# Moving two output products and the scaling of the values in a gated delta-rule attention kernel

## The chip, the cores and the metric

The kernel runs on one core of a Trainium2 chip. The metric is device time in microseconds. Engine names: PE is TensorE (PEld its weight loads), DVE is VectorE, ACT is ScalarE, POOL is GpSimd, SP is SyncE, whose queue issues most of the DMAs.

## The reference

`x` has 4 sequences of 2048 tokens of 256 numbers. The output is `x + attention(xn) + experts(xn)`, where `xn` is the layer norm of `x`. The experts are a top-2 choice of 8 small networks. The attention is a gated delta rule with 8 heads, keys of 128 and values of 64:

```
q, k, v = silu(conv4(xn @ Wq)), silu(conv4(xn @ Wk)), silu(conv4(xn @ Wv))   # causal convolution, 4 taps
q, k = l2norm(q) / sqrt(128), l2norm(k)
for each token t and head:
    S = S * exp(g_t);  u = (v_t - k_t S) * beta_t;  S = S + k_t^T u;  o_t = q_t S
o = rmsnorm(o) * norm_w * silu(xn @ Wg)
attention = o @ Wo
```

## The kernel before, in words

The program has three parts. The first, to about 350 us, normalises and routes; the second, to about 880 us, runs the experts; the third is the attention with the final sum, `attention` in the code. The change touches only the third.

**Tiling.** The four sequences are four lanes of 32 partitions. A chunk is 32 tokens of each of the lanes, so 128 rows; a group is 4 chunks (`GROUP`), and there are 16 groups. Inside a chunk the recurrence is turned into products with a 32x32 triangular inverse; from chunk to chunk the state `S` is carried, so chunks run strictly one after the other.

**Stages.** `sweep` (L897) writes out, for every engine, `first()` and then `scan(m, parity, m + 1)` for each group. A scan goes through the 4 chunks of group m and, in the gaps, makes the key part (column pairs 0 to 3 and part of 4) of group f = m + 1. `after_keys(f, ...)` follows, between two scans: it makes the values (pairs 4 and 5) and queries (pairs 6 to 9) of f, turns the keys to rows, multiplies keys by keys, forms the triangular inverse on DVE (`invert`, L1434) and finishes the last chunks of group m.

A **pair** of projected columns passes four steps: projection on PE (`project`, L955, product at L973), `tap3` on ACT (L1222; tails at L1228, a scaled copy at L1230), six multiply-adds and a head correction on DVE (`taps`, L1382; L1392 and L1398), `silu` on ACT (L1233; L1243). The scaled copies go to two alternating buffers. For the queries `squares` (L1247) and `norms` (L991) follow.

**Order.** Each engine runs a hand-written order, and the engines meet at counted semaphores; `wait(engine, name, count)` is L821. On DVE `invert` is a chain of 69 short steps, each waiting for the one before; after each step it takes one or two pieces of other work from the generator `others` (L1547): outputs 2 and 3 of group m, the taps of pairs 4 to 9, the four `values`, the first `read` and `residual` of the next scan.

**Values.** PE turns each chunk's values to rows in PSUM (`values`, L1030; L1038). DVE multiplies them by a power of the key norm for each token and head (`values`, L1420; one operation of 128x512 at L1425) into `vr`. The residual (L1484) reads `vr`.

**Outputs.** For chunk c PE turns the gated result (`turn`, L1110), ACT copies it to `oT` (`turn`, L1296; L1300), PE multiplies by `wo` (`out`, L1121; 4 matmuls at L1127, shown as 8 passes) into the bank `pE`, DVE adds the result to the residual row `xr` (`out`, L1531; L1535), and SP stores it (`store`, L928). Outputs 0 and 1 of a group are made in its own scan, in chunks 2 and 3, between the key read and the solve; outputs 2 and 3 at the start of `after_keys`. `load_rows` (L921) of the next group waits until all four are stored. The bank `pE` is the odd half of `pS`, which the state products (L1095) also write.

**A chunk of the scan**: PE reads the state with the keys (L1056); DVE scales it (L1477) and forms the residual (L1484); PE applies the inverse (`solve`, L1071; L1079); ACT spreads the result (L1293); PE makes the state products (L1095) and DVE adds them (L1492); PE and ACT also read the state with the queries (L1067, L1280, the latter 8 activations of 128x64 from PSUM).

**At the end of `after_keys`** PE makes the query-by-key products (L1026), which wait for the last silu, then gate product 3 (L987). Only when that is done is the next block of columns loaded (`load_columns`, L909; L912); projection 0 of the next group and then the solve of chunk 0 follow on PE. `gather` (L1662) on POOL fetches the expert rows of the group with 8 indirect DMAs, and starts when the stretch between the scans begins.

## Time and profile before

| | |
|---|---|
| median of 3 runs | 2941.7 us (2938.32 to 2942.73) |
| the profiled execution | 2933.21 us |
| its span in the trace | 2931.6 us |
| mean granted clock of TensorE | 0.957 |
| busy: PE, PEld | 2322.2 us (79%), 1682.8 us (57%) |
| busy: DVE | 2039.1 us (70%) |
| busy: ACT | 1250.7 us (43%) |
| busy: POOL | 1151.7 us (39%) |

Busy shares are of the whole span; the three parts of the program have different limits. The granted clock is a share of 2.4 GHz: 1.00 is that level and 0.50 is 1.2 GHz. A line number in a row is a line of the code above. Idle time in square brackets is what the engine stood still before the row, and what ended it; "issue" is nothing that the profile shows, "remote" a release whose sender the profile does not tell.

### The profile page before, as it was taken

The numbers are of one execution on the slowest core, as the hardware profiler recorded it, in microseconds if no ns is written. First come the engines' busy times: TensorE is split into PE (matmuls) and PEld (weight loads), VectorE is DVE, ScalarE is ACT, GpSimd is POOL, SyncE is SP. The second block draws the span as 40 slices with busy tenths as digits, with TensorE's granted clock in tenths as the row PEclk, the third lists the DMA queues.
The fourth block names the chain that finished last, engine by engine and source line by source line (L and its number), as shares of the span: only waits on it lengthen the run. The fifth ranks groups of instructions, "written<-read, shape, count | busy, mean of one in ns | idle before, by whom it ended". The sixth has DMA issues, their size and how long they took to land. (4 is left out here: it accounts for less than half of the span.)

```text
span 2931.6 us, 93096 instructions
## 1 busy us (share of the span) xinstructions
PE 2322.2 (79%) x36510; PEld 1682.8 (57%) x36542; DVE 2039.1 (70%) x3917; ACT 1250.7 (43%) x3095; POOL 1151.7 (39%) x1143
## 2 busy tenths in 40 slices
PE   3344199999996788797887879788797977879786
PEld 3333189999993456464554646556464554646545
DVE  4332522323235888888889888988888888888885
ACT  0000034444344455455544455555454544555443
POOL 3443434444443244252433435234252433435333
PEclk9999899999998999999999999999998999999998
DMA  4333522222221010101101011010100101011010
GB/s 137 107 114 130 176 76 73 71 72 72 72 70 32 18 30 16 36 10 32 31 13 38 6 36 31 13 29 16 36 24 18 31 13 38 6 36 31 13 29 10
DMA packets 105639, 135.01 MB, mean 46 GB/s; under 512 B 39360, under 2 KB 78816, under 8 KB 105056
## 3 DMA queue, kind: packets, MB, share of 16 engines
q0 software_dynamic: 23552, 61.38, 6.8%
q1 hardware_dynamic: 62448, 40.55, 5.4%
q10 hardware_dynamic: 19312, 28.33, 2.7%
q8 instruction: 254, 4.16, 0.6%
q14 instruction: 73, 0.60, 0.1%
HBM read 76.18 MB, written 54.00 MB: 44 GB/s over the span
## 5 line engine op out<-in xcount | busy, mean ns | idle before, releaser
L1392 DVE SCALAR_TENSOR_TENSOR att_cv<-att_psA,att_cw,att_cv 128x508 f32<-128x508 f32 (+2 forms) x660 | 459.6, 734 | 72.2 <-ACT att_cv L1230 72.0
L973 PE MATMUL att_psA<-att_xt,att_wqkv 128*128 128x512 f32 x880 | 425.2, 628 | 67.3 <-DMA att_xt<-xn_cols 46.2
L1691 POOL TENSOR_TENSOR att_Sd<-att_S,att_mst 128x1024 f32<-128x1024 f32 x128 | 243.4, 1902 | 537.8 <-DVE att_S L1492 537.8
L973 PEld LDWEIGHTS att_psA<-att_xt,att_wqkv 128*128 128x128 f32 x880 | 167.4, 201 | 266.8 <-issue 197.7
L1095 PE MATMUL att_psS<-att_W,att_ktok 128*128 128x128 f32 x2048 | 257.1, 279 | 35.0 <-ACT att_W L1293 27.0
L1095 PEld LDWEIGHTS att_psS<-att_W,att_ktok 128*128 128x128 f32 x2048 | 241.3, 193 | 50.4 <-ACT att_W L1293 33.6
L734 PE MATMUL moe_psHT<-moe_xT,moe_w1s 128*128 128x128 f32 x2176 | 268.7, 277 | 0.0
L744 PE MATMUL moe_psY<-moe_w,moe_hT 128*128 x1088 | 257.8, 380 | 0.0
L734 PEld LDWEIGHTS moe_psHT<-moe_xT,moe_w1s 128*128 128x128 f32 x2176 | 257.1, 194 | 0.2
L1678 POOL TENSOR_TENSOR att_qg<-tri_q,att_mst 128x512 f32<-128x512 f32 x32 | 34.9, 1091 | 554.8 <-DMA att_mst<-token_stats 546.8
L701 DVE TENSOR_TENSOR moe_y<-moe_psY,moe_b2b 128x256 f32<-128x256 f32 x136 | 57.8, 425 | 271.5 <-PE moe_psY L744 161.3
L675 ACT ACTIVATE moe_hT<-moe_psHT,moe_b1T 128x128 f32<-128x128 f32 x544 | 155.1, 368 | 202.3 <-PE moe_psHT L734 202.3
L1392 DVE SCALAR_TENSOR_TENSOR att_cv<-att_psC,att_cw,att_cv 128x508 f32<-128x508 f32 (+2 forms) x300 | 212.2, 732 | 26.5 <-ACT att_cv L1230 13.2
L1293 ACT ACTIVATE att_W<-att_psC 32x512 f32<-32x512 f32 x256 | 150.3, 587 | 157.9 <-PE att_psC L1079 154.8
L744 PEld LDWEIGHTS moe_psY<-moe_w,moe_hT 128*128 128x128 f32 x1088 | 196.9, 191 | 21.3
L638 POOL DMA_DIRECT2D expert_out<-moe_y x136 | 105.3, 774 | 231.6 <-DVE moe_y L701 217.3
L1492 DVE TENSOR_TENSOR att_S<-att_psS,att_Sd 128x1024 f32<-128x1024 f32 x128 | 155.9, 1218 | 52.0 <-PE att_psS L1095 52.0
L973 PE MATMUL att_psC<-att_xt,att_wqkv 128*128 128x512 f32 x400 | 185.0, 606 | 6.5 <-DVE att_cv L1398 5.8
L693 DVE COPY moe_w1s<-moe_w 128x1024 f32 x136 | 94.4, 694 | 119.0 <-issue 106.4
L1465 DVE TENSOR_TENSOR att_lanes<-att_lanes,att_lane_t 128x30 f32<-128x30 f32 (+14 forms) x480 | 157.3, 328 | 8.2
L632 POOL DMA_INDIRECT moe_xt<-xn_rows,moe_ids x136 | 132.1, 971 | 78.4 <-issue 40.5
L1463 DVE TENSOR_TENSOR att_lane_t<-att_lanes 128x30 f32<-128x30 f32 (+14 forms) x480 | 156.5, 326 | 8.0 <-issue 0.2
(243 smaller groups left out, 4456.2 us busy)
## 6 DMA issues: line engine op xcount, KB each, us to landing
expert_out<-moe_y POOLq DMA_DIRECT2D x136, 128.0 KB
route_x_in<-in_L_attn_x_dram SPq DMA_DIRECT2D x64, 128.0 KB, 3.9
xn_rows<-route_xn ACTq DMA_DIRECT2D x16, 512.0 KB, 3.8
xn_cols<-route_xnT ACTq DMA_DIRECT2D x16, 512.0 KB, 3.1
moe_w<-in_L_ffn_W_dram ACTq DMA_DIRECT2D x2, 4096.0 KB, 30.1
att_xt<-xn_cols SPq DMA_DIRECT2D x16, 512.0 KB, 4.3
att_xr<-in_L_attn_x_dram SPq DMA_DIRECT2D x64, 128.0 KB
out_dram<-att_xr SPq DMA_DIRECT2D x256, 32.0 KB, 1.7
```

Of the source, the lines that this page charges most:

```text
L632: pool.indirect_dma_start(xt[:, par], None, xn_d[:, :], bass.IndirectOffsetOnAxis(ap=ids[:, par, 0:1], axis=0)).then_inc(x_loaded[par], 16)
L675: last = nc.scalar.activation(hT[:, par, c], psHT[par][:, c * P:(c + 1) * P], ACT.Relu, bias=b1T[:, bass.ds(e * HC + c, 1)])
L734: last = nc.tensor.matmul(psHT[par][:, c * P:(c + 1) * P], w1s[:, par, d, c * P:(c + 1) * P], xT[:, par, d], start=(d == 0), stop=(d == DC ...
L744: last = nc.tensor.matmul(psY[par][:, 0:D], hT[:, par, c], w2[:, bass.ds(e, 1), c].rearrange("p o n -> p (o n)"), start=(c == 0), stop=(c ...
L973: last = MM(pair_bank(m, j)[:, h, :], wqkv[:, c, (2 * j + h) * P:(2 * j + h + 1) * P], xt[:, c, :], start=(c == 0), stop=(c == DC - 1))
L1095: last = MM(pS[:, h // 4, 2 * DV * (h % 4):2 * DV * (h % 4) + 2 * DV], ktok[:, c % 2, h, :], W[:, h, 2 * two:2 * two + 2, :], start=True, ...
L1293: last = A(W[r, :, l, :], heads(pC[r, 0, :]), ACT.Copy)
L1392: V.scalar_tensor_tensor(out=late, in0=by_lane(src[:, h, :])[:, :, 0:LT - d], scalar=cw[:, 2 * j + h, TAPS - 1 - d:TAPS - d], in1=late, op ...
L1463: link(V.tensor_tensor(tmp, lanes[:, j + 1:32, j:j + 1].to_broadcast([P, 31 - j, j]), lanes[:, j:j + 1, 0:j].to_broadcast([P, 31 - j, j]), ...
L1465: link(V.tensor_tensor(lanes[:, j + 1:32, 0:j], lanes[:, j + 1:32, 0:j], tmp, op=ALU.add))
L1492: V.tensor_tensor(new, pS[:, :, :].rearrange("p b (h l v) -> p (b h) l v", l=2, v=DV), old, op=ALU.add).then_inc(s["s_done" if two else "s ...
L1691: G.tensor_tensor(new, old, bc(mst[:, par, c, 4 + 2 * two:6 + 2 * two, :], 3, DV), op=ALU.mult).then_inc(s["sd_done" if two else "sd_half" ...
```

## The change

The four scalings of the values by DVE (one operation of 128x512 each) become 8 activations of 128x64 each on ACT, one per head, placed among the steps of pairs 7 to 9. PE makes outputs 0 and 1 of group m no longer in chunks 2 and 3 of the scan but in `after_keys`, after the values of f are turned, and into another bank (`pB`, which the key turns use); DVE adds them after the taps of pair 9. Projection 9 moves ahead of the turning of values 2 and 3. In the last group, with no `after_keys`, both are made in chunk 3. `oT` gets three buffers, so that chunks 0 and 1 are kept. The order of the outputs becomes 2, 3, 0, 1 (`outs_made`), for the stores of SP too. The scaled key read and the squares of the output share one buffer, the mask `negb` is kept once and broadcast, and `ctmp` is smaller. Lines that stand between those shown are left out.

```diff
@@ -768,12 +768,12 @@
         wqkv, wg, wo, cw, nw, params = (loaded_params[n] for n in ("wqkv", "wg", "wo", "cw", "nw", "loaded"))
-        identb = sb("identb", [P, P], BF16); negb = sb("negb", [P, HU, CT], BF16)
+        identb = sb("identb", [P, P], BF16); negb = sb("negb", [P, CT], BF16)
         half = sb("half", [P, U]); mhalf = sb("mhalf", [P, H])
...
         kT = sb("kT", [P, 2, H, GT]); qT = sb("qT", [P, H, GT]); vc = sb("vc", [P, VC, GT]); cv = sb("cv", [P, 2, 2, GT]); sq = sb("sq", [P, 2, GT])
-        tails = sb("tails", [P, QKV, LANES, 3]); corr = sb("corr", [P, QKV, LANES, 3]); ctmp = sb("ctmp", [P, QKV, LANES, 3])
+        tails = sb("tails", [P, QKV, LANES, 3]); corr = sb("corr", [P, QKV, LANES, 3]); ctmp = sb("ctmp", [P, QKV, LANES, 2])
         gate = sb("gate", [P, GROUP, HV])
@@ -783,11 +783,11 @@
         S = sb("S", [P, LANES, HV]); Sd = sb("Sd", [P, LANES, HV])
-        passing = sb("passing", [P, 2, HV]); ks, osq = passing[:, 0], passing[:, 1]
+        ks = sb("ks", [P, HV])[:, :]; osq = ks
         R = sb("R", [P, HV]); W = sb("W", [P, H, LANES, DV])
...
         ss = sb("ss", [P, H]); f1 = sb("f1", [P, H]); fo = sb("fo", [P, H])
-        oT = sb("oT", [P, VC, P]); yb = sb("yb", [P, GROUP, 2, D]); xr = sb("xr", [P, GROUP, D])
+        oT = sb("oT", [P, 3, VC, P]); yb = sb("yb", [P, GROUP, 2, D]); xr = sb("xr", [P, GROUP, D])
@@ -799,8 +799,8 @@
                       "ks_ready s_read w_ready aw_ready sup_ready otr_ready wo_ready",
-            "scalar": "tap3_done tails_done silu_done sq_ready gate_done dec_done ktok_done w_spread t2_done oT_done",
-            "vector": "tap taps_done norm_read nq_done nk_done kk_used qk_used vr_done elim "
+            "scalar": "tap3_done tails_done silu_done sq_ready gate_done dec_done ktok_done w_spread t2_done oT_done vr_done",
+            "vector": "tap taps_done norm_read nq_done nk_done kk_used qk_used elim "
                       "ks_scaled r_done o_sum s_half s_done ss_done o2_done o3_done acc1_done acc2_done fin_done",
@@ -890,6 +890,14 @@
+        def out_bank(c):
+
+            return pE[:, 0:D] if c >= 2 else pB[:, 0, D * c:D * c + D]
+
+        def outs_made(m, c):
+
+            return GROUP * m + (c if m == NG - 1 else (c + 2) % GROUP) + 1
+
         def units(cp):
@@ -926,7 +934,7 @@
             def store(m, c):
-                wait(sp, "fin_done", GROUP * m + c + 1)
+                wait(sp, "fin_done", outs_made(m, c))
                 for l in range(LANES):
@@ -939,7 +947,7 @@
                     load_stats(f, 1 - par)
-                for c in range(GROUP):
+                for c in range(GROUP) if f is None else (2, 3, 0, 1):
                     store(m, c)
@@ -977,7 +985,7 @@
                 elif c == 1:
-                    wait(pe, "fin_done", GROUP * m)
+                    wait(pe, "fin_done", GROUP * m - 2)
                 elif c == 2:
@@ -1006,7 +1014,7 @@
                 MM(pB[:, 1, :], tri_gt[:, :], qg[:, :, :, :], start=True, stop=False)
-                MM(pB[:, 1, :], identb[:, :], negb[:, :, :], start=False, stop=True).then_inc(s["dexp_ready"], 1)
+                MM(pB[:, 1, :], identb[:, :], bc(negb[:, :], 1, HU), start=False, stop=True).then_inc(s["dexp_ready"], 1)
@@ -1086,7 +1094,8 @@
                     wait(pe, "ktok_done", 2 * n + 2)
-                    wait(pe, "fin_done", n - 1 if c else n)
+                    if c == 0:
+                        wait(pe, "fin_done", n)
                     wait(pe, "s_done", n)
@@ -1121,10 +1130,13 @@
                 wait(pe, "oT_done", n + 1)
-                wait(pe, "s_done", n + (2 if c + 1 < GROUP else 1))
-                wait(pe, "fin_done", n)
+                if c >= 2:
+                    wait(pe, "s_done", GROUP * (m + 1))
+                    wait(pe, "fin_done", outs_made(m, c) - 1)
+                else:
+                    wait(pe, "ktok_done", 2 * GROUP * (m + 1) + (4 if m < NG - 1 else 0))
                 for j in range(VC):
-                    last = MM(pE[:, 0:D], oT[:, j, :], wo[:, j, :], start=(j == 0), stop=(j == VC - 1))
+                    last = MM(out_bank(c), oT[:, min(c, 2), j, :], wo[:, j, :], start=(j == 0), stop=(j == VC - 1))
                 last.then_inc(s["wo_ready"], 1)
@@ -1149,9 +1161,12 @@
                 norms(f, 0)
+                project(f, 9)
                 values(f, 2)
                 values(f, 3)
-                project(f, 9)
+                if m is not None:
+                    out(m, 0)
+                    out(m, 1)
                 norms(f, 1)
@@ -1177,8 +1192,9 @@
                         read_keys(m, par, c)
-                    if c >= 2:
-                        out(m, c - 2)
+                    if not more and c == 3:
+                        out(m, 0)
+                        out(m, 1)
                     if c == 0:
@@ -1271,6 +1287,17 @@
+            def values(m, c):
+
+                n = GROUP * m + c
+                wait(act, "vtr_ready", n + 1)
+                wait(act, "knorm_done", m + 1)
+                wait(act, "r_done", GROUP * m)
+                for h in range(H):
+                    cols = slice(DV * h, DV * h + DV)
+                    last = A(vr[:, c, cols], token_bank(c)[:, cols], ACT.Copy, scale=knorm[:, c * H + h:c * H + h + 1])
+                last.then_inc(s["vr_done"], 1)
+
             def read(m, par, c):
@@ -1296,8 +1323,11 @@
                 wait(act, "otr_ready", n + 1)
-                wait(act, "wo_ready", n)
-                A(oT[:, :, :], turned(c).rearrange("p (j n) -> p j n", j=VC), ACT.Copy).then_inc(s["oT_done"], 1)
+                if c == 3:
+                    wait(act, "wo_ready", outs_made(m, 2))
+                else:
+                    wait(act, "wo_ready", outs_made(m - 1, 3 if c == 2 else c))
+                A(oT[:, min(c, 2), :, :], turned(c).rearrange("p (j n) -> p j n", j=VC), ACT.Copy).then_inc(s["oT_done"], 1)
@@ -1317,11 +1347,15 @@
                 tokens(f, par, 1, 1)
+                values(f, 0)
                 silu(f, par, 7)
                 squares(f, par, 7)
+                values(f, 1)
                 tap3(f, par, 9)
+                values(f, 2)
                 silu(f, par, 8)
                 squares(f, par, 8)
+                values(f, 3)
                 silu_gate(f, 2)
@@ -1376,7 +1410,7 @@
             V = nc.vector
-            V.tensor_scalar(negb[:, :, :], bc(tri_q[:, :], 1, HU), -1.0, -NEG, ALU.add, ALU.mult).then_inc(masks, 1)
+            V.tensor_scalar(negb[:, :], tri_q[:, :], -1.0, -NEG, ALU.add, ALU.mult).then_inc(masks, 1)
             V.tensor_scalar(wo[:, :, :], wo[:, :, :], nw[:, 0:1], DV ** 0.5, ALU.mult, ALU.mult).then_inc(masks, 1)
@@ -1416,13 +1450,6 @@
                 V.tensor_tensor(at, pS[:, cp, :].rearrange("p (u n) -> p u n", u=HU), at, op=ALU.mult).then_inc(s["qk_used"], 1)
-
-            def values(m, c):
-                n = GROUP * m + c
-                wait(dve, "vtr_ready", n + 1)
-                wait(dve, "knorm_done", m + 1)
-                wait(dve, "r_done", GROUP * m)
-                V.tensor_tensor(heads(vr[:, c, :]), heads(token_bank(c)), bc(knorm[:, c * H:(c + 1) * H], 2, DV), op=ALU.mult).then_inc(s["vr_done"], 1)
@@ -1531,8 +1558,8 @@
                 wait(dve, "acc2_done", n + 1)
-                wait(dve, "wo_ready", n + 1)
-                V.tensor_tensor(xr[:, c, :], pE[:, 0:D], xr[:, c, :], op=ALU.add).then_inc(s["fin_done"], 1)
+                wait(dve, "wo_ready", outs_made(m, max(c, 1)))
+                V.tensor_tensor(xr[:, c, :], out_bank(c), xr[:, c, :], op=ALU.add).then_inc(s["fin_done"], 1)
@@ -1554,14 +1581,13 @@
                         yield from taps(f, par, j)
-                    for c in (0, 1):
-                        values(f, c)
+                    yield from taps(f, par, 8)
+                    yield from taps(f, par, 9)
+                    if m is not None:
+                        out(m, 0)
                         yield
-                    yield from taps(f, par, 8)
-                    for c in (2, 3):
-                        values(f, c)
+                        out(m, 1)
                         yield
-                    yield from taps(f, par, 9)
                     read(f, par, 0)
@@ -1580,8 +1606,9 @@
                         residual(m, c)
-                    if c >= 2:
-                        out(m, c - 2)
+                    if not more and c == 3:
+                        out(m, 0)
+                        out(m, 1)
                     fill = taps(f, 1 - par, c) if more else iter(())
...
                         queries(m, par, 0)
```

## Rows read from the trace of the kernel before

**Rows 1.** Busy time by stretch: scan, between the scans, query products with gate 3.

```profile
core 0: us, PE busy (x) PEld busy (x) DVE busy (x) ACT busy (x) POOL busy (x), PEclk, DMA share, GB/s
1867.15:1928.05 60.90, 55.48 (x1266) 41.91 (x1267) 52.37 (x70) 36.41 (x87) 31.43 (x27) 1.00 0.03 7
1928.05:1990.10 62.05, 48.77 (x725) 26.11 (x712) 56.76 (x126) 27.35 (x62) 17.22 (x17) 0.92 0.15 42
...
1974.80:1982.30 7.50, 6.59 (x272) 4.10 (x272) 6.92 (x19) 1.03 (x1) 0.00 (x0) 0.55 0.02 4
```

**Rows 2.** Waits of PE, 1200 to 2800 us: total us, times, longest us.

```profile
PE att_psS L1026 <- ACT att_qT L1243: 55.6, 13, 5.0
...
PE att_psC L1079 <- DVE att_Y L1467: 1.0, 1, 1.0
```

**Rows 3.** Timeline of DVE between the scans: start us, us, what.

```profile
1959.65 1.28 DVE L1425 TENSOR_TENSOR att_vr<-att_psS,att_knorm 128x512 f32<-128x512 f32 x2
...
1987.38 1.95 DVE L1467 STREAM_TRANSPOSE att_Y<-att_lanes 128x1024 f32<-128x1024 f32 x1
```

**Rows 4.** Timeline of ACT, the same stretch.

```profile
1950.03 0.60 ACT L1255 ACTIVATE att_gate<-att_psS 128x512 f32<-128x512 f32 x1 [2.86 <-remote]
...
1952.93 0.19 ACT L1228 ACTIVATE att_tails<-att_psA 128x24 f32<-128x24 f32 x1 [1.27 <-remote]
...
1958.55 1.15 ACT L1271 ACTIVATE att_ktok<-att_psB,att_mst 128x128 f32<-128x128 f32 x4
...
1966.83 0.19 ACT L1228 ACTIVATE att_tails<-att_psA 128x24 f32<-128x24 f32 x1 [5.01 <-PE att_psA L973]
1966.92 1.26 ACT L1230 ACTIVATE att_cv<-att_psA,att_cw 128x512 f32<-128x512 f32 x2
...
1973.59 1.15 ACT L1243 ACTIVATE att_qT<-att_cv 128x512 f32<-128x512 f32 x2 [2.80 <-DVE att_cv L1398]
...
1984.35 1.74 ACT L1280 ACTIVATE att_t<-att_psC,att_mst 128x64 f32<-128x64 f32 x8 [1.36 <-PE att_psC L1067]
```

**Rows 5.** Timeline of PE, the same stretch.

```profile
1926.64 1.57 PE L1016 MATMUL att_psA<-att_kT 128*32 128x32 f32 x161
1930.00 1.02 PE L1016 MATMUL att_psA<-att_kT 128*32 128x32 f32 x95 [1.79 <-issue]
...
1936.91 1.97 PE L1127 MATMUL att_psS<-att_wo,att_oT 128*128 128x256 f32 x8
1938.81 1.92 PE L987 MATMUL att_psS<-att_wg,att_xt 128*32 128x512 f32 x16
...
1974.80 2.35 PE L1026 MATMUL att_psS<-att_qT,att_kT 128*32 128x32 f32 x159 [3.79 <-ACT att_qT L1243]
...
1979.37 2.95 PE L987 MATMUL att_psC<-att_wg,att_xt 128*32 128x512 f32 x16
...
1986.47 3.70 PE L973 MATMUL att_psA<-att_xt,att_wqkv 128*128 128x512 f32 x8 [1.72 <-DMA att_xt<-xn_cols]
1990.10 1.10 PE L1079 MATMUL att_psC<-att_R,att_Y 32*32 32x64 f32 x64
```

**Rows 6.** Timelines of DVE and PE, the end of another such stretch.

```profile
2237.76 1.91 DVE L1467 STREAM_TRANSPOSE att_Y<-att_lanes 128x1024 f32<-128x1024 f32 x1
...
2239.65 5.40 PE L973 MATMUL att_psA<-att_xt,att_wqkv 128*128 128x512 f32 x8 [2.38 <-DMA att_xt<-xn_cols]
```

**Rows 7.** Timelines of DVE and PE in chunk 3 of the next scan.

```profile
2036.50 0.69 DVE L1484 TENSOR_TENSOR att_R<-att_vr,att_passing 128x512 f32<-128x512 f32 x1
2037.74 0.42 DVE L1535 TENSOR_TENSOR att_xr<-att_psS,att_xr 128x256 f32<-128x256 f32 x1 [0.55 <-PE att_psS L1127]
...
2037.56 1.10 PE L1079 MATMUL att_psC<-att_R,att_Y 32*32 32x64 f32 x64
```

**Rows 8.** Timeline of ACT at gate 1 and pair 7, two other groups.

```profile
2698.61 0.60 ACT L1255 ACTIVATE att_gate<-att_psS 128x512 f32<-128x512 f32 x1
...
2702.21 0.19 ACT L1228 ACTIVATE att_tails<-att_psA 128x24 f32<-128x24 f32 x1 [1.97 <-PE att_psA L973]
...
957.37 1.14 ACT L1271 ACTIVATE att_ktok<-att_psB,att_mst 128x128 f32<-128x128 f32 x4 [1.62 <-remote]
```

## The prediction

> **What bounds the kernel now.** I read the page first: VectorE (DVE) is busy 70% of the span (table above). That average mixes three programs, so the next view is the attention part, which repeats 16 groups of four chunks, each group with two stretches. In the **scan** (1867.15 to 1928.05) TensorE is busy 55.48 of 60.90 us and DVE 52.37. **Between the scans** (1928.05 to 1990.10) DVE is busy 56.76 of 62.05 us, TensorE 48.77, ScalarE only 27.35 [rows 1]. So DVE looks like the bound there, and both halves of the change take work from it or bring work to it.
>
> The third view, the waits of TensorE, says something else. The first solve of the next scan (L1079) needs the inverse (L1467) from DVE, and in 13 groups waited for it once, for 1.0 us; the query products L1026 waited 13 times for ScalarE's last silu, 55.6 us in all [rows 2]. In the group I follow, the inverse is done at 1987.38 + 1.95 = 1989.33, but the solve starts at 1990.10 [rows 3, 5], 0.77 later. In another group the inverse is done at 2237.76 + 1.91 = 2239.67, and only then projection 0 starts and takes 5.40: the solve is 5.30 later [rows 6]. Over the 15 groups followed by another scan the gap runs from 0.15 to 5.30, 1.86 in the mean. What ends last is a chain: taps of pair 9, silu (1973.59), query products (1974.80), gate product 3 (1979.37 to 1982.32), load of the next columns, projection 0 (1986.47 to 1990.17), solve [rows 4, 5]. DVE is only just behind it. A gain needs both shortened.
>
> One more thing in that chain: TensorE idles 3.79 us before the query products [rows 5], and from 1974.80 to 1982.30 its granted clock is 0.55, nearly all of it at the lower level, 1.2 GHz [rows 1].
>
> **The change, part by part.** Times are those of this group.
>
> *Values off DVE.* Four L1425 go; two together take 1.28 [rows 3]: 2.56 us less DVE work.
>
> *Values on ScalarE.* Each becomes 8 activations of 128x64 out of PSUM, 32 a group. The same form is L1280: 8 in 1.74 [rows 4], so 4 x 1.74 = 7.0 us. ScalarE has idle time, but not everywhere: from pair 7 (1952.93) it runs without a break until 1966.83 - 5.01 = 1961.82 [rows 4], and the first two values are put right there. My ledger: tokens end at 1959.7, values 0 at 1961.45, silu and square of pair 7 (2.1, they end at 1961.8 now) at 1963.55, values 1 at 1965.3, copy of pair 9 (1.35) at 1966.65, against 1968.18 now [rows 4]. TensorE has projection 9 ready by 1963.3: its 3.7 us [rows 5] start when the taps of pair 7 end, since it no longer stands behind values 2 and 3. DVE goes from pair 7 (done by 1959.65, rows 3) straight to the taps of pair 8 and is through by 1965.4, elimination steps included. It then waits for ScalarE, about 1.2 us. Pair 9 takes from 1968.18 to 1973.55, 5.4, and ends at 1972.0 instead.
>
> *Two outputs between the scans, DVE side.* L1535 takes 0.42 alone [rows 7], about 0.35 in a row: 0.7 more. DVE in all: -2.56 + 0.7 + 1.2 = -0.66; the inverse is done at 1988.67.
>
> *Two outputs, TensorE side.* A product is 8 matmul passes, 1.97 us [rows 5], so 3.9. They stand behind values 3, which needs ScalarE's values 1 (1965.3): outputs 1965.9 to 1969.8, a norm and the key read to 1971.5, gate product 2 (1.92, rows 5) to 1973.4. ScalarE takes that gate (0.6) before the last silu, so the silu starts at 1973.95 instead of 1973.59: the earlier end of pair 9 is lost, and the chain starts 0.36 **later**. Values 2 and 3 and pair 8's silu and square end at 1972.3 and fit before it.
>
> *What the filling gives back.* The 3.79 us of idle TensorE shrink to about 1.2. If it then stays at 2.4 GHz, the queries cost what the key products, the same 256 matmuls, cost at full clock, 1926.64 to 1931.02 = 4.4, and gate 3 costs 1.92 for 2.95 [rows 5]: 6.3 for 7.5 here. Over the groups this stretch lasts 7.9 in the mean: 1.6 saved, and 0.3 more where projection 0 is slow, as in 5.40 for 3.70 [rows 5, 6]. No row shows it at full clock after a short idle, so I bound it: the chain moves by +0.36 (nothing saved) or by -1.5 (all of it). I take the second, because the clock is 1.00 throughout the scan, where the gaps are short [rows 1]. The chain then ends 1.86 - 1.5 = about 0.4 after the old end of the inverse; groups differ and the later of chain and inverse counts, so I say 0.6 for 1.86: **1.26 a group**.
>
> A rule speaks against moving a multiply to ScalarE. Row first: 8 activations in 1.74, 0.22 each [rows 4]. The Trainium skill, ScalarE: Activation LUTs, section Rules for kernel authors, gives multiplies to VectorE and budgets about 0.3 us an activation plus 0.83 ns an element. By it the 32 would cost an estimated 11.3 us; the trace does not agree, its row is two thirds of that.
>
> *The scan.* In chunk 3 the output product stands between the key read and the solve: the solve starts at 2037.56, the residual it needs was done at 2037.19 [rows 7]. Without the product about 0.26 earlier, and the rest of the chunk follows, since there DVE waits for the state products; its own 0.55 wait and 0.42 for the output [rows 7] vanish under that wait. In chunk 2 the residual is later than the product: nothing. 0.26 a group. The last scan gets both products in chunk 3: 3.9 us where the residual covers 3.1, so 0.8 lost once, with DVE idle anyway.
>
> *Queues.* SP now stores in the order 2, 3, 0, 1, and the load of the next residual rows waits for those stores: from the start of the stretch it moves to about 1978, its data done by about 1982, when the column load is issued (gate 3's end, now 1982.32). Its reader is the scan's expert rows, long after. If they do meet, the column load is late by up to a microsecond. POOL's gather stays. Gate product 1 waits for two outputs less, both long done. The shared buffer for scaled keys and squares, the broadcast mask and the smaller scratch add no instruction: nothing, within 0.1 us a group either way.
>
> Sum: 15 x (1.26 + 0.26) - 0.8 = 22 us less. The profiled execution took 2933.21 (span 2931.6), the median of the runs 2941.7, 8.5 above it; 22 off the median is 2919.7, say **2920**. A difference of 0.2%, 5.9 us, is about what a measurement of this kernel can tell from none.
>
> **Rivals.**
> *No gain at the clock.* The idle time only moves, for instance to the wait of values 3 for ScalarE (to 1965.3), and the queries stay at the lower level. Then +0.36 - 0.26 = +0.1 a group, 1.5 + 0.8 us in all: 2944. For it: DVE's relief hardly counts, since the chain ends last. Against: 3.9 us of work where TensorE idles. Chance 0.22; a change that reaches nothing on the path is this case too.
> *The outputs hold the gate (slower).* The last silu is already held by gate product 2, so whatever lengthens values 1, values 3 or the outputs reaches the solve in full. If the two outputs ran wholly at 1.2 GHz they would cost 3.9 more; half of that, 1.9 a group, makes 15 x (1.9 + 0.1) + 0.8 = +31: 2973. For it: the clock falls in this stretch now. It decides from 0.5 us of extra up. Chance 0.13.
> *ScalarE dearer.* If an activation of values costs what one of L1271's costs, 4 in 1.15 = 0.29 [rows 4], the four values take 2.2 more, all before the last silu: 15 x (2.2 + 0.1) + 0.8 = +35, 2977. The same shape in L1280 speaks against: 0.03. By the rule of the Trainium skill cited above it would be an estimated 4.3 more a group, 3006.
> *The rows leave the gather.* Between the scans ScalarE stands still 2.86 us before gate 1 and 1.27 before pair 7 [rows 4], 4.13 together, while gather and row load move data at once. In the group at 2698 it did not wait for that gate, and 1.97 before pair 7 [rows 8]. If the row load is the cause, 15 x 2.2 = 33 more: 2887. Against: in the first group the gather ran with no row load, and ScalarE still waited, 1.62 in one place alone [rows 8]. Chance 0.12.
>
> **How the numbers follow.** Forecast 0.50, rivals 0.22, 0.13, 0.03, 0.12. Faster by over 0.2%: forecast and gather case, 0.62 less a little for a forecast at its lower bound: 0.60. Same: 0.23. Slower: 0.17. The forecast's own range is 2905 to 2934. The range for 8 in 10 takes in no gain and part of both outer cases: 2892 to 2957.
>
> **What would show it.** Right: no L1425 on DVE, 8 x 0.22 in its place on ScalarE; the granted clock near 1.0 in queries and gate 3; the solve within 0.6 us of the inverse in most groups; a DVE wait of about 1.2 us before pair 9; scans 0.26 shorter; the row load near the column load. Wrong: the lower clock under the outputs or still under the queries; a solve as late after the inverse as now; a column load held by the row load; a group under 120 us, which would mean that the stall at gate 1 is gone.

## The result, and the profile after

The changed kernel is **slower**: 2960.11 us (median of 10 runs) against 2939.02 for the kernel before on the same chip, a ratio of 1.0078, 95% interval [1.0057, 1.0099]. The forecast was 2920, 0.7% less than before. The tables below are read from one profiled execution of each kernel; those two are 29.2 us apart, the medians 21.1.

The page first (its span, and from part 1 the share of each engine):

```profile
span 2960.8 us, 93575 instructions
...
PE 2329.7 (79%) x36541; PEld 1696.6 (57%) x36542; DVE 2006.8 (68%) x3853; ACT 1354.4 (46%) x3607; POOL 1152.5 (39%) x1143
```

The work moved as the diff says: DVE has 32 us less than in the table of before, ACT 104 more (forecast: 16 x 7.0 = 112), TensorE 7.5 more. So the time went into waits or into slower work. I split both traces at the last state addition of each scan (L1492 before, L1519 now) and at the solve of the next chunk 0, and averaged over the groups (the stretch between the scans begins 4.3 us earlier by this split than in rows 1):

| us, mean of one group | before | changed |
|---|---|---|
| between the scans, to the solve (15) | 67.66 | 68.43 |
| scans 0 to 14, from the solve | 57.20 | 57.96 |
| last scan | 53.83 | 56.05 |
| half clock (1.2 GHz) between the scans | 11.4 | 7.1 |
| half clock in chunk 2, scans 0 to 14 | 0 | 2.7 |
| end of the inverse to the solve | 1.77 | 2.04 |

With the first solve 2.5 us later (993.1, now 995.6), this makes 15 x 0.77 + 15 x 0.76 + 2.2 + 2.5 = 27.7 of the 29.2 us between the two spans. The 2.5 can't be laid to the change: over the traces of all kernels here the first solve lies between 990.2 and 997.2, in no order with their edits. Half of the rest lies in the scan, where I had forecast a gain.

**The scan.** In both kernels chunk 2 lasts 15.87 us from state addition to state addition when nothing disturbs it. After the change it lasts 17.3 to 17.5 in ten scans of 15 and 19.4 in one, and these eleven are exactly the scans with a part of chunk 2 at the lower clock. In the kernel before chunk 2 was longer too in three scans (16.6 to 17.9), but never at the lower clock. Over the 15 scans the mean of chunk 2 goes from 16.17 to 17.17. TensorE in chunk 2 of scan 2, changed kernel (start us, us; in brackets what it stood still before the row):

```profile
1279.51 1.10 PE L1064 MATMUL att_psC<-att_S,att_kT 128*32 128x64 f32 x64
1282.91 1.09 PE L1087 MATMUL att_psC<-att_R,att_Y 32*32 32x64 f32 x64 [2.30 <-issue]
1283.93 1.57 PE L1075 MATMUL att_psC<-att_S,att_qT 128*32 128x64 f32 x64
1285.44 1.12 PE L1053 MATMUL att_psB<-ident,att_kT 128*128 128x128 f32 x4
1286.34 2.65 PE L1104 MATMUL att_psS<-att_W,att_ktok 128*128 128x128 f32 x16
```

The same stretch of the kernel before:

```profile
1270.97 1.10 PE L1056 MATMUL att_psC<-att_S,att_kT 128*32 128x64 f32 x64
1272.00 1.99 PE L1127 MATMUL att_psS<-att_wo,att_oT 128*128 128x256 f32 x8
1274.41 1.10 PE L1079 MATMUL att_psC<-att_R,att_Y 32*32 32x64 f32 x64 [0.42 <-issue]
1275.43 1.10 PE L1067 MATMUL att_psC<-att_S,att_qT 128*32 128x64 f32 x64
1276.47 0.66 PE L1045 MATMUL att_psB<-ident,att_kT 128*128 128x128 f32 x4
1276.96 1.95 PE L1095 MATMUL att_psS<-att_W,att_ktok 128*128 128x128 f32 x16
```

From key read to solve it takes 3.40 and 3.44 us: the residual decides, as forecast. But the output product that stood there filled the wait. Without it TensorE idles 2.30 us, and behind the solve the same rows are longer: 1.57 for 1.10, 1.12 for 0.66, 2.65 for 1.95. The busy time by stretch, changed kernel, up to the solve and behind it:

```profile
core 0: us, PE busy (x) PEld busy (x) DVE busy (x) ACT busy (x) POOL busy (x), PEclk, DMA share, GB/s
1279.51:1283.00 3.49, 1.19 (x71) 1.06 (x74) 2.52 (x4) 1.35 (x3) 2.75 (x2) 1.00 0.02 5
1283.00:1289.10 6.10, 6.10 (x160) 5.72 (x163) 3.78 (x7) 4.79 (x16) 0.00 (x0) 0.72 0.02 4
```

And the kernel before:

```profile
1270.97:1274.40 3.43, 3.02 (x73) 2.39 (x73) 2.49 (x4) 1.34 (x3) 2.79 (x2) 1.00 0.02 5
1274.40:1280.30 5.90, 5.89 (x216) 5.50 (x217) 5.37 (x8) 4.66 (x15) 0.04 (x1) 1.00 0.10 25
```

The granted clock is 0.72 behind the idle time, a part of it at 1.2 GHz, where it was 1.00. DVE waits for the state products behind it; the kernel before first, where this wait was 0.37, then the changed one:

```profile
1278.95 1.23 DVE L1492 TENSOR_TENSOR att_S<-att_psS,att_Sd 128x1024 f32<-128x1024 f32 x1 [0.37 <-PE att_psS L1095]
```

```profile
1289.03 1.23 DVE L1519 TENSOR_TENSOR att_S<-att_psS,att_Sd 128x1024 f32<-128x1024 f32 x1 [2.29 <-PE att_psS L1104]
```

The waits of TensorE from 1000 to 2860 us (total, times, longest), beside [rows 2]; a line of the kernel before first, then the changed one:

```profile
PE att_psC L1079 <- issue: 32.0, 30, 1.8
```

```profile
PE att_psC L1087 <- issue: 84.6, 45, 2.3
PE att_psA L981 <- DMA att_xt<-xn_cols: 35.8, 14, 4.0
...
PE att_psS L1034 <- ACT att_qT L1259: 19.0, 14, 1.4
```

The wait for the last silu shrank as meant, to 19.0 from 63.2 in the same 1860 us (55.6 in the shorter window of rows 2). The wait ahead of the solves grew by 52.6: 2.30 - 0.38 in chunk 2 and 1.59 in chunk 3, where no product is left either.

**Between the scans.** The group that ends with the solve at 2008.91. Busy time of the query products with gate 3 (columns as above):

```profile
1991.84:1999.00 7.16, 4.40 (x272) 2.85 (x272) 6.61 (x18) 1.16 (x2) 0.00 (x0) 1.00 0.25 68
```

ACT and DVE around pair 9:

```profile
1977.08 1.79 ACT L1298 ACTIVATE att_vr<-att_psS,att_knorm 128x64 f32<-128x64 f32 x8
...
1980.91 1.73 ACT L1298 ACTIVATE att_vr<-att_psS,att_knorm 128x64 f32<-128x64 f32 x8
...
1990.61 1.18 ACT L1259 ACTIVATE att_qT<-att_cv 128x512 f32<-128x512 f32 x2
```

```profile
1983.91 0.75 DVE L1426 SCALAR_TENSOR_TENSOR att_cv<-att_psA,att_cw,att_cv 128x508 f32<-128x508 f32 x1 [1.48 <-ACT att_cv L1246]
...
1989.66 0.42 DVE L1562 TENSOR_TENSOR att_xr<-att_psB,att_xr 128x256 f32<-128x256 f32 x1
...
2004.82 1.94 DVE L1494 STREAM_TRANSPOSE att_Y<-att_lanes 128x1024 f32<-128x1024 f32 x1
```

TensorE, and the queue of SP:

```profile
1983.25 3.62 PE L1139 MATMUL att_psB<-att_wo,att_oT 128*128 128x256 f32 x16
...
1991.84 1.65 PE L1034 MATMUL att_psS<-att_qT,att_kT 128*32 128x32 f32 x159 [1.35 <-ACT att_qT L1259]
1996.09 1.00 PE L1034 MATMUL att_psS<-att_qT,att_kT 128*32 128x32 f32 x95 [2.60 <-issue]
...
1996.94 1.90 PE L995 MATMUL att_psC<-att_wg,att_xt 128*32 128x512 f32 x14
...
2003.58 5.40 PE L981 MATMUL att_psA<-att_xt,att_wqkv 128*128 128x512 f32 x8 [2.29 <-DMA att_xt<-xn_cols]
2008.91 1.10 PE L1087 MATMUL att_psC<-att_R,att_Y 32*32 32x64 f32 x64
```

```profile
1996.36 2.72 SPq L934 DMA_DIRECT2D att_xr<-in_L_attn_x_dram  x4
1999.17 0.55 SPq L920 DMA_DIRECT2D att_xt<-xn_cols  x1
```

Beside [rows 1, 5]: the idle time before the queries shrank from 3.79 to 1.35, and the clock is 1.00 where it was 0.55, as forecast. But the query products stop for 2.60 us on their own ("issue"), so from first to last they take 5.25 us. Gate 3 takes 1.90 for 2.95. Then the clock falls in the next hole, the wait for the columns, and projection 0 takes 5.40. The row load stands directly ahead of the column load. (The means over all groups are in the section on why the prediction was wrong; they are less clear than this group.)

### The profile page after: what moved, and what is told of

Same layout as the page of the kernel before. It is cut to its first block and busy times, and to the rows that moved or that the text cites. A ratio compares the mean times of both kernels' runs of the same rounds, so it can differ in the third digit from the quotient of the medians.

```text
span 2960.8 us, 93575 instructions
## 1 busy us (share of the span) xinstructions
PE 2329.7 (79%) x36541; PEld 1696.6 (57%) x36542; DVE 2006.8 (68%) x3853; ACT 1354.4 (46%) x3607; POOL 1152.5 (39%) x1143
## 5 line engine op out<-in xcount | busy, mean ns | idle before, releaser
L981 PE MATMUL att_psA<-att_xt,att_wqkv 128*128 128x512 f32 x880 | 434.5, 640 | 87.0 <-DMA att_xt<-xn_cols 50.6
L1104 PE MATMUL att_psS<-att_W,att_ktok 128*128 128x128 f32 x2048 | 263.5, 283 | 33.2 <-ACT att_W L1320 27.0
L1104 PEld LDWEIGHTS att_psS<-att_W,att_ktok 128*128 128x128 f32 x2048 | 248.7, 197 | 46.4 <-ACT att_W L1320 32.0
L1519 DVE TENSOR_TENSOR att_S<-att_psS,att_Sd 128x1024 f32<-128x1024 f32 x128 | 156.0, 1218 | 84.0 <-PE att_psS L1104 84.0
L744 PEld LDWEIGHTS moe_psY<-moe_w,moe_hT 128*128 128x128 f32 x1088 | 196.4, 190 | 21.1
L1492 DVE TENSOR_TENSOR att_lanes<-att_lanes,att_lane_t 128x30 f32<-128x30 f32 (+14 forms) x480 | 157.1, 327 | 8.3
```

Of the source, the lines that this page charges most:

```text
L744: last = nc.tensor.matmul(psY[par][:, 0:D], hT[:, par, c], w2[:, bass.ds(e, 1), c].rearrange("p o n -> p (o n)"), start=(c == 0), stop=(c ...
L981: last = MM(pair_bank(m, j)[:, h, :], wqkv[:, c, (2 * j + h) * P:(2 * j + h + 1) * P], xt[:, c, :], start=(c == 0), stop=(c == DC - 1))
L1104: last = MM(pS[:, h // 4, 2 * DV * (h % 4):2 * DV * (h % 4) + 2 * DV], ktok[:, c % 2, h, :], W[:, h, 2 * two:2 * two + 2, :], start=True, ...
L1492: link(V.tensor_tensor(lanes[:, j + 1:32, 0:j], lanes[:, j + 1:32, 0:j], tmp, op=ALU.add))
L1519: V.tensor_tensor(new, pS[:, :, :].rearrange("p b (h l v) -> p (b h) l v", l=2, v=DV), old, op=ALU.add).then_inc(s["s_done" if two else "s ...
```

## The experiments

Every kernel was timed in five rounds beside the kernel before; ratios are to that kernel. Its own median was 2939 for the first four experiments and 2929 to 2931 for the others, so kernels are compared by their ratios. When two ratios are compared, the doubt of the difference is the two half intervals, added as squares. The diffs are shortened, and the comments in them are added.

**Either half alone.** Values back on DVE, outputs moved as in the change (`outs_only`):

```diff
-                values(f, 0)       # four of them, on ACT
+                    for c in (0, 1):   # on DVE, and (2, 3) after pair 8, as before
+                        values(f, c)
```

> The changed kernel with the values scaled by VectorE again, so only the two output products are moved. Clock theory (the product that left chunk 2 of the scan leaves TensorE idle there for 2.3 us before the solve, and its granted clock falls afterwards): most groups show half clock in chunk 2, whose state is then done 17.4 us after the last in place of 15.9, about +1.0 a group in the mean; chunk 3 is 0.28 shorter; between the scans VectorE has 0.7 more and TensorE's queries start after a shorter idle. In all about +13 us against the kernel before, 2952. Rival theory (the values on ScalarE cause the loss): no half clock in chunk 2, and 2939.

Measured: 2975.63, **1.0146** [1.0118, 1.0173]. And the kernel before with the values on ACT and projection 9 ahead of values 2 and 3 (`values_only`):

> The kernel before with the values on ScalarE and projection 9 ahead of values 2 and 3, the output products left in the scan. Clock theory: no half clock in any chunk of the 15 scans with filling, chunk 2 at 15.87 in nearly all groups; between the scans the last silu is no longer held by a gate product behind two outputs and starts about 0.7 us earlier than in the kernel before, so about -8 us, 2931. Rival theory (ScalarE, now without a break from pair 7 to pair 9, holds the chain): the last silu starts 0.5 us or more later than before, +8 us or more, 2947.

Measured: 2932.62, **0.9985** [0.9963, 1.0007]. So the outputs are the loss, and the values are no part of it. `values_only` came as the clock theory had it (2931); `outs_only` lost about three times the 13 us that the theory gave it, so the clock in chunk 2 is not all that the outputs cost. The halves don't add up: their product would be 1.0131, and the change costs 1.0078. In `outs_only` chunk 2 ran partly at the lower clock in 8 of 15 scans; in `values_only` in none. There the queries end 0.9 us earlier than in the kernel before and the solve follows the inverse by 0.84 instead of 1.77; the inverse itself came at 66.0 for 65.9.

**Is it the idle time in chunk 2?** The changed kernel with four matmuls of the same size in the place of the output product; their result is not used (`fill_chunk2`). The same with 32 columns in place of 256: as many instructions and weight loads, less work in the array (`pad_chunk2`).

```diff
                         read_keys(m, par, c)
+                    if more and c == 2:
+                        for j in range(VC):
+                            MM(pE[:, 0:D], ident[:, :], wo[:, j, 0:D], start=(j == 0), stop=(j == VC - 1))
```

> The changed kernel with four matmuls of 128x256 put where the output product stood in chunk 2 (result unused, overwritten by the state product). Clock theory: no half clock in chunk 2, its state done 15.87 us after the last in nearly all groups instead of 17.4 in 11 of 15: -15 us against the changed kernel, 2945. If the clock has nothing to do with it and the position of the instructions in TensorE's stream decides, -15 as well, but then the same for the four narrow matmuls of pad_chunk2.

> As fill_chunk2, with the same number of matmuls at the same place but 32 columns wide, so that TensorE's idle time is nearly as long as in the changed kernel. Clock theory: half clock in chunk 2 of most groups, nothing gained against the changed kernel, 2957 to 2960. Supply theory (number and position of TensorE's instructions decide): the stalls go, 2945.

Measured: 2950.46, **1.0047** [1.0023, 1.0070], and 2964.52, **1.0099** [1.0071, 1.0127]. TensorE in chunk 2 of one scan with the fill:

```profile
1271.33 1.99 PE L1197 MATMUL att_psS<-att_wo,ident 128*128 128x256 f32 x8
1273.70 1.10 PE L1087 MATMUL att_psC<-att_R,att_Y 32*32 32x64 f32 x64 [0.38 <-issue]
1274.73 1.10 PE L1075 MATMUL att_psC<-att_S,att_qT 128*32 128x64 f32 x64
1275.76 0.66 PE L1053 MATMUL att_psB<-ident,att_kT 128*128 128x128 f32 x4
1276.25 1.95 PE L1104 MATMUL att_psS<-att_W,att_ktok 128*128 128x128 f32 x16
```

And with the pad:

```profile
1534.08 1.08 PE L1197 MATMUL att_psS<-att_wo,ident 128*128 128x32 f32 x8
1536.45 1.09 PE L1087 MATMUL att_psC<-att_R,att_Y 32*32 32x64 f32 x64 [1.29 <-issue]
1537.48 1.86 PE L1075 MATMUL att_psC<-att_S,att_qT 128*32 128x64 f32 x64
1539.27 1.12 PE L1053 MATMUL att_psB<-ident,att_kT 128*128 128x128 f32 x4
1540.18 2.36 PE L1104 MATMUL att_psS<-att_W,att_ktok 128*128 128x128 f32 x16
```

With two microseconds of idle work the rows behind are back at 1.10, 0.66 and 1.95, the lower clock is left in one scan of 15 (pad: 9, change: 11), and the mean scan falls from 57.96 to 56.75, below the 57.20 of before. By the ratios it is worth 0.31% or some 9 us, a difference with a doubt of 0.32%; the profiled spans are 18.6 apart. The fill against the pad is 0.52%, with a doubt of 0.37%, so the theory that it was the number of instructions in flight falls. Two more pairs below differ by the same fill alone, and both are clear of noise: `columns_first` and `fill_columns_first`, 1.0068 and 1.0027 (0.41%, doubt 0.28%), and `outs_late` and `fill_outs_late`, 1.0095 and 1.0037 (0.58%, doubt 0.30%). In their traces the lower clock is in chunk 2 of 7 and 11 scans without the fill and of none with it. Together they show the clock as the cause of the loss in the scan, and put it at 0.3 to 0.6%.

**The queue of SP.** The row load behind the column load, in `outs_only` (`outs_columns_first`), in the change (`columns_first`), and in the filled kernel (`fill_columns_first`):

```diff
-                load_rows(m)
                 if f is not None:
                     load_columns(f)
                     load_stats(f, 1 - par)
+                load_rows(m)
```

> outs_only with one change in SP's order: the load of the next columns stands ahead of the load of the residual rows. Queue theory (the two late stores and the row load, now right ahead of the column load in one queue, delay it): from the end of gate product 3 to the solve 8.6 us as in the kernel before, where outs_only shows 10.3; about -1.7 a group, -26 us against outs_only, 2950. Rival theory (the outputs hurt between the scans only through TensorE and its clock): nothing gained, 2973 to 2976.

> The changed kernel with the same change in SP's order. Queue theory: from the end of gate product 3 to the solve 9.3 us in the changed kernel, 8.6 here; -0.5 to -0.8 a group, 2950. Rival theory: nothing gained, 2960.

> Both repairs on the changed kernel: the filling product in chunk 2 and the columns loaded first. If clock and queue together are the whole loss, 2943 or less, the level of the kernel before or a little under; if a third cost is left in the stretch between the scans, 2950 as in fill_chunk2.

Measured: 2962.86, **1.0105** [1.0083, 1.0127] (`outs_only` 1.0146); 2953.02, **1.0068** [1.0045, 1.0090] (change 1.0078); 2935.65, **1.0027** [1.0010, 1.0044] (`fill_chunk2` 1.0047). In `outs_only` the column load is issued up to 3.9 us after the end of gate product 3 (0.90 in the mean), in the change up to 0.8 (0.29), in the kernel before 0.1. The first pair differs by 0.41%, with a doubt of 0.35%: about 12 us where the queue theory had 26. In the change itself (0.10%) and in the filled kernel (0.20%) the gain can't be told from none.

The trace of `columns_first` goes against the theory: from the end of gate 3 to the solve it takes 9.9 us, where the theory had 8.6 and the change has 9.4. The columns are issued 0.1 after gate 3 there, but from issue to landing they take 5.05 us, in the change 4.65, in the kernel before 4.43. In the six kernels here with the columns first it is 4.8 to 5.1. So the order takes away the wait in the queue, and the load itself takes longer with the row load issued right behind it, where the kernel before had its row load 39 us earlier. That the two loads get in each other's way is a guess; no run moves the row load away.

**A smaller move.** Values on ACT, columns first, output 0 left in chunk 2 and only output 1 moved, so that only chunk 3 loses its product (`one_moved`):

```diff
-                    out(m, 0)
                     out(m, 1)      # between the scans
+                    if c == 2:     # in the scan, as before
+                        out(m, 0)
```

> Values on ScalarE, columns loaded first, output 0 left in chunk 2 of the scan (a real product in the gap) and only output 1 moved between the scans. Both theories: no half clock in chunk 2 (15.87), chunk 3 at 15.10 instead of 15.38, between the scans at least as short as in values_only; 4 us less than values_only, 2928, faster than both kernels. If a product between the scans costs even so, 2933 or more.

Measured: 2927.25, **0.9985** [0.9971, 0.9999]. TensorE idles before the solve of chunk 3 then, but only in one scan of 15 was the clock low in that chunk. It is the one kernel whose interval lies below 1, and barely. The forecast of 4 us less than `values_only` missed: that kernel has the same 0.9985 with no output moved, so moving output 1 is worth nothing that can be measured.

**Do the outputs hold the gate?** Outputs 0 and 1 behind gate 2 instead of ahead of it, in `columns_first` (`outs_late`) and in `fill_columns_first` (`fill_outs_late`):

```diff
-                    out(m, 0)
-                    out(m, 1)
                 norms(f, 1)
                 read_keys(f, par, 0)
                 project_gate(f, 2)
+                    out(m, 0)      # both only where m is not None
+                    out(m, 1)
```

> The changed kernel with the column load issued ahead of the row load (as columns_first, 1.0068), and outputs 0 and 1 made behind gate product 2 instead of ahead of it, so that gate 2 and with it the last silu no longer wait for them. Theory A (the outputs hold the gate, and the silu is late by it, 0.5 us a group in the trace against 0.36 forecast): silu and query products 0.5 to 1.0 earlier, ratio 0.998 to 1.003 with the scan's lower clock left, 2.3 to 2.7 us a scan. Theory B (the silu hangs on the taps of pair 9, which ScalarE's 7 us of values delay, not on the outputs): the same ratio as columns_first, 1.005 to 1.009.

> The same with the four matmuls of fill_chunk2 in chunk 2 of the scan (as fill_columns_first, 1.0027). Theory A: 0.994 to 0.999, since the clock in the scan and the late silu are both gone. Theory B: 1.001 to 1.004.

Measured: 2955.59, **1.0095** [1.0074, 1.0117], and 2940.17, **1.0037** [1.0016, 1.0058]. Both miss theory A. In `outs_late` the last silu does start earlier, 49.2 us after the stretch begins for 50.7 in `columns_first`, and the query products end at 55.4 for 56.8. The solve follows only 0.9 earlier and the inverse comes 0.5 later. In the filled pair the silu starts at 49.2 for 49.4, the inverse comes 1.9 later, and the solve 0.9 later. Neither gained anything that can be measured. So the hold is seen in one pair of traces and is worth nothing in time there.

**What the clock is worth at the queries.** The kernel before, with idle matmuls where TensorE waits for the last silu: six in the kernel before (`fill_before_queries`), four in `values_only` (`values_fill_queries`).

```diff
                 norms(f, 2)
+                wait(pe, "vr_done", GROUP * (f + 1))
+                for j in range(6):
+                    MM(pE[:, 0:D], ident[:, :], wo[:, j % VC, 0:D], start=True, stop=True)
                 queries(f, par, 0)
```

> The kernel before, with six idle matmuls of 128x256 (about 2.9 us) ahead of the query products, where TensorE stands still 4.2 us in the mean; nothing else is changed. Forecast's theory (filling this idle time keeps the clock at 2.4 GHz through queries and gate 3, 1.3 to 1.6 us a group): 16 to 24 us less, ratio 0.992 to 0.995, with the query products at about 4.4 and gate 3 at 1.9. Rival (the query products take 4.9 with short stops of the engine's own at either level, and only gate 3 gains, 0.5 to 0.6 us, part of it then waits for the inverse): 3 to 8 us less, 0.997 to 0.999. Second rival (the fill holds the queries where the idle time is short): 1.000 to 1.003.

> The kernel with the values on ScalarE alone (values_only, 0.9985) and four idle matmuls of 128x256 (about 1.9 us) ahead of the query products, where TensorE stands still 2.5 us in the mean there; the outputs stay in the scan. Theory (the two add up: DVE has 1.3 to 2.6 us less to do, so that the chain's gain at gate 3 is not waited away by the inverse): the start of the solve 0.5 to 0.8 us a group earlier than in values_only, ratio 0.994 to 0.997. Rival (the inverse or the column load takes the place of the chain): same as values_only, 0.997 to 1.000.

Measured: 2925.70, **0.9989** [0.9972, 1.0006], and 2925.00, **0.9983** [0.9963, 1.0003], where each time the rival had put it; neither can be told from no change. The query products (L1026) and gates 2 and 3 (L987 into `psC`), 1000 to 2860 us (busy, mean ns | idle before), first in the kernel before:

```profile
L987 PE MATMUL att_psC<-att_wg,att_xt 128*32 128x512 f32 x480 | 71.0, 698 | 1.8 <-issue 1.8
...
L1026 PE MATMUL att_psS<-att_qT,att_kT 128*32 128x32 f32 x3840 | 56.1, 237 | 82.7 <-ACT att_qT L1243 63.2 <-issue 19.5
```

and with the fill:

```profile
L987 PE MATMUL att_psC<-att_wg,att_xt 128*32 128x512 f32 x480 | 61.9, 621 | 1.3 <-issue 1.3
...
L1026 PE MATMUL att_psS<-att_qT,att_kT 128*32 128x32 f32 x3840 | 40.7, 200 | 46.2 <-issue 29.3 <-ACT att_qT L1246 17.0
```

The clock comes back: half clock between the scans falls from 11.4 to 6.4 us a group. The busy time of the query products falls by 15.4 us, but 9.8 of that returns as stops of their own. Of L987 only gate 3 became shorter, by 9.1 (gate 2 takes 28.5 in both). That is 14.7 us in 15 groups, 1.0 each, where the forecast had 1.6; and the solve starts 0.5 earlier.

## Why the prediction was wrong

The forecast was 22 us less, and the traces show 27.7 more up to the end of the last scan. Of these 49.7 us, 15 x 2.03 lie between the scans (-1.26 forecast, +0.77 measured), 15 x 1.02 in the scan (-0.26 and +0.76), 1.4 in the last scan, and 2.5 ahead of the first solve. So two steps failed.

**The step that failed in the scan** is "In chunk 2 the residual is later than the product: nothing." Measured: 1.00 us more a scan in chunk 2. I priced the chunk by its wait alone and never asked what the idle time does to the clock, although I did so two paragraphs above for the stretch between the scans. There the second bound was taken "because the clock is 1.00 throughout the scan, where the gaps are short"; but the scan had that clock with its output products in the gaps, and the change takes them out.

**The step that failed between the scans** is the second bound in "What the filling gives back": the chain was to end 1.5 us earlier, +0.36 for a later silu and 1.9 saved behind it. Measured, from the start of the stretch to the solve: the last silu starts 0.56 later (50.09, now 50.65), query products with gate 3 take 0.59 less (7.76, now 7.17), and from the end of gate 3 to the solve it takes 0.77 more (8.60, now 9.38).

*The saving at the queries* was mis-sized, 1.6 for 0.59. The clock did come back; the query products last 4.9 for 5.0 us and gate 3 2.3 for 2.8. The full-clock price of 4.4 was read from key products that already held an "issue" stop of 1.79 [rows 5]; in the queries at full clock that stop was 2.60 in the group shown. Two means of the prediction are also a little high: the stretch of queries and gate 3 lasted 7.76 before and not 7.9, and the solve followed the inverse by 1.77 and not 1.86.

*The end of the chain* was to gain 0.3 at projection 0. In the 14 groups with a column load, projection 0 starts 0.4 later after gate 3, and it takes over 4.5 us in 8 groups, before in 4: 0.46 more in the mean. Half of the first is the row load ahead in the queue (0.2; the forecast's "late by up to a microsecond" was right, 0.8 at most), half a longer column load. The place of the row load was right too: forecast 54.3 us into the stretch (1978), measured 55.2 in the group shown (1996.36). But a delay there was not in the sum. The second is the clock once more: it is no longer low at the queries and falls in the next hole instead.

**What held.** The four values cost 7.07 us on ACT in this group (forecast 7.0), DVE's wait before pair 9 is 1.48 (1.2), the two output products take 3.62 (3.9), so no lower clock there in this group, pair 9 begins 1.1 earlier in the mean (1.55), and chunk 3 of the scan is 15.10 for 15.38 beside [rows 7]: 0.28 (0.26). The last silu starting 0.56 later (0.36) is partly luck: in three groups it starts at 54.5 to 54.7 (see the rivals), in the other twelve at 49.7 in the mean, 0.4 earlier than before.

**The last scan** costs 2.2 for the 0.8 forecast: chunk 2 is 14.93 for 13.66 with 3.4 us at the lower clock, chunk 3, with both products, 13.88 for 13.34. All nine kernels with both products in chunk 3 there show 55.6 to 57.2 for this scan, the other five 53.8 to 54.3.

**The rivals.** "No gain at the clock" (2944) had a small loss, and its reason was wrong: the clock did rise at the queries. "The outputs hold the gate" needed the outputs at 1.2 GHz. In the group shown above and in ten others they take 3.62 and aren't, but in four groups of 15 they take 4.65 to 5.30. In three of these four the last silu is the late one. TensorE and then ACT in one of them (the solve is at 1760.3):

```profile
1735.01 1.09 PE L1046 MATMUL att_psS<-ident,att_vc 128*128 128x128 f32 x4 [2.89 <-ACT att_vr L1298]
1735.89 4.84 PE L1139 MATMUL att_psB<-att_wo,att_oT 128*128 128x256 f32 x16
1740.66 0.64 PE L1006 MATMUL att_psB<-att_sq,att_sel 128*32 128x128 f32 x16
```

```profile
1741.44 1.06 ACT L1266 ACTIVATE att_sq<-att_qT 128x1024 f32<-128x1024 f32 x1 [2.65 <-PE att_psB L1006]
```

TensorE waits 2.89 us for a value on ACT, runs the outputs at the lower clock, and ACT waits 2.65 for the norm behind them; only then come the last value, gate 2 and the silu. That is this rival's chain. These three stretches last 71.6 us in the mean, the other twelve 67.64, where the kernel before had 67.66: in this trace the three hold all of the 0.77. Its hold is not a steady cost, though. The trace of `columns_first` has one group with slow outputs and no such late silu, and `outs_late`, which takes the outputs out of this chain, was compared with that kernel and gained nothing. "ScalarE dearer" fell (7.07 us for the four values; by its own terms its second figure is 3009, not 3006, and nothing rests on it), and so did "the rows leave the gather": gate 1 and pair 7 still wait 2.78 and 1.24 us in this group, with no row load near. What the experiments show as a cause, a lower clock in the scan, was none of my cases.

**What stays open.** `fill_columns_first` is still 0.27% above the kernel before. Its profiled execution doesn't show that loss: its scans are 0.44 us shorter, its last scan 3.1 longer, between the scans it is even. A single profiled execution and the median of the timed ones can differ by more than that.

One lead is in the traces. In both kernels the clock falls 7 to 9 us into the stretch between the scans, behind a stop of the key products, in some groups: 3 of 15 before, 6 now. The groups without it last 67.18 before and 67.15 now, those with it 69.58 and 70.34; the three with slow outputs and a late silu are among the six. In the nine kernels with both outputs moved it is in 6 to 13 groups of 15, in the five others in 3 to 6. Moving both outputs goes with it, then, and within each kernel these groups are 0.6 to 3.5 us longer than the rest. Why it comes more often was not tested; the fill in chunk 2 does not take it away (8 groups with it, 6 without, from one execution each).

## What to carry to other kernels

Work on TensorE that stood in a wait cost nothing there, and taking it out cost time: before moving a product, ask what its place does for the clock of the work behind it. Count a gain from a higher clock only on the time in which the engine works, and look first for stops inside the row; then follow the chain to its end, since the clock may fall in the next hole. Where two loads of one queue come close together, look at their time to landing too, and not only at when they are issued: with the columns first their wait in the queue was gone, but they took 5.05 us for 4.65.

## What was unexpected in the hardware

Where the clock falls is not read from the length of the idle time alone. Before the solve TensorE idles 1.75 us in chunk 1, 2.30 in chunk 2 and 1.59 in chunk 3 of the changed kernel, and only in chunk 2 the clock fell, in 11 of 15 scans. With the pad the idle time shown is 1.29 and it still fell in 9 of 15, with short passes of 32 columns ahead of it; with passes of 256 columns and 0.38 idle, in one.

TensorE stops on its own ("issue") inside long rows of small matmuls, for up to 1.8 us in the query products of the kernel before and up to 2.7 in those of the changed one. With idle matmuls ahead of the query products the clock is higher, their stops grow from 19.5 to 29.3 us in all, and 9.8 of the 15.4 us that the busy time gave are lost again. What the engine does in such a stop, no run here shows.
